# A decoder layer on one core: scratch for the attention probabilities written in four permuting transfers and read back in one

## The chip, the core and the metric

One NeuronCore of one Trainium2 chip runs the whole layer in one launch. The metric is the device time of one execution in microseconds, as the median of several runs. A profile of one further execution was taken; all rows below are from it.

## The reference

Inputs are x (4 x 256 x 512, float32), a context (4 x 64 x 512) and the weights. Three blocks follow each other, each with a residual and a layer norm behind it:

```
attn = einsum('ds,td->st', w1, w2) * sparse_mask
x = layernorm(x + gelu(einsum('bds,st->bdt', x, attn) + b2))

q = rope(x @ wq)            # 32 heads of 128
k = rope(ctx @ wk); v = ctx @ wv      # 8 heads, each for 4 query heads
p = softmax(q k^T / sqrt(128) + mask)    # 64 keys
x = layernorm(x + (p v) @ wo)

routing = softmax(mean(x[:, 107:-1]) @ router_W.T + router_b)
x = layernorm(x + x @ W.T + b + 2 * einsum(x A, B, routing))
```

## The kernel before

Five engines have an instruction list each, written out by hand, in a fixed order; semaphores order the work between them. float32 products are made in three passes of a shorter format, for which every operand is split into a high part (a copy on ScalarE, names ending in `_hi`, line 864) and a low part (the rest, a subtraction on VectorE, line 1265, or on GpSimd, `_lo`). So a product is three matmuls (lines 352 to 354).

The part around the change is the attention. A loop of trips g = 0 to 7 runs over the 8 key heads; LAST is 7. In each trip there are four units u = 0 to 3 of 8 row tiles each (two query heads and half of the rows). For a unit TensorE makes two queries (`query`, into `bank`), ScalarE copies them (`q_copy`), VectorE and GpSimd turn them by position (`q_cos`, line 1397, `q_sin`, line 1899, `q_rot`, line 1409), TensorE makes the scores (line 460), and the softmax follows: `mask_scores`, `row_max`, `shift` (line 1435) on VectorE, `exps` on ScalarE, `row_sum` (line 1440), `row_inverse` (line 1444) on VectorE, `probs` (line 1905) on GpSimd. Trip g works on the third and fourth unit (u = 2, 3) of trip g - 1 and on the first and second of its own.

The probabilities of a unit have to be transposed before they meet the values. VectorE's transpose (`pt_turn`, line 1449) turns only within blocks of 32 x 32, so the blocks have to change places first. That goes by way of a scratch in DRAM, `SAVE`, with two places (u even, u odd). SyncE issues it, in `spread`: it waits for the probabilities (`p_done`), issues one write of SM, 128 rows of 2 KB; then it waits until the unit before has left the one buffer PB (`pt_turned`), and until the write has landed; then it issues four reads into a quarter of PB's rows each, in pieces of 32 numbers (128 bytes). `pt_turn` waits for all four (64 counts of `pt_in`) and turns PB into SM; ScalarE's `pt_hi` and GpSimd's `pt_lo` (line 1911) split the result for TensorE's `attend`.

SyncE's order in a trip: first query weights of the next trip (`load_wq(g + 1, 0)`), `spread` of units 2 and 3 of the trip before, output weights, key and value weights, a piece of the feed-forward weights (trips 1 to 5), second query weights (`load_wq(g + 1, 1)`), `spread` of units 0 and 1. Each load waits until its buffer's content has been split.

Other places that are named below: `accumulate` (line 1472) adds an attention tile from its bank to X, and TensorE waits for it before it uses the bank again; TensorE's `keys(g + 1)` waits in its bank for `q_rot(g, 2, 0)`; in trip 7, which has no `keys`, `attend` follows at once. `v_lo` splits the values of a trip (VTl), `k_cos` (line 1385) begins the rotation of the keys; the next trip's first query takes the bank that it reads.

Of the kernel before, what the change touches and what calls it, by code (L numbers as in the profile page):

```python
# [8 lines left out]
F32 = mybir.dt.float32  # L9
# [6 lines left out]
P = 128  # L16
# [15 lines left out]
def decoder_layer(nc, x, ctx_in, amask, w1, w2, b2, smask, wq, wk, wv, wo, fW, fb, fA, fB, rW, rb, rope, out):  # L32
# [13 lines left out]
    HALF = 512  # L46
# [10 lines left out]
    with ExitStack() as es:  # L57
# [23 lines left out]
        SM = sb("SM", [P, 2, HALF])  # L81
        PTh, PTl = (sb(f"PT{s}", [P, 2, 2, HALF], F32R) for s in "hl")
        PB = sb("PB", [P, HALF])
        SAVE = nc.dram_tensor("probs_save", (2, P, HALF), F32, kind="Internal").ap()
        MSK = sb("MSK", [P, NT, KS])
        COS = sb("COS", [P, S])
        SIN = sb("SIN", [P, S])
# [29 lines left out]
        at_mm at_masked at_hi at_lo_even at_lo_odd y_mm gelu_done x_added ln_stats ln_mean ln_guess ln_newton ln_out eps_set ln_first ln_step ln_recip ln_pool out_done out_even  # L117
        bias_zero wq_hi wq_lo wo_hi wo_lo wkv_hi wkv_lo k_mm k_sw k_cos k_sin k_add k_rot v_mm v_hi v_lo
        q_mm q_cp q_cos q_sin q_rot s_mm s_masked s_max s_sub s_exp s_sum s_inv p_done
        p_saved pt_in pt_turned t_mm pt_hi pt_lo pt_hi_last pt_lo_last vw_mm vw_hi vw_lo vw_raw vw_split half_hi half_raw half_lo half_split pv_mm  # L120
        ft_in ft_turned f_hi f_lo tile_sum mean_out lg_mm lg_step lg_exp r_out rt_mm rt_out tt_mm ts_out ts_hi ts_lo
        fy_mm fy_out bias_in s_begun""".split()
        sm = {n: sem(n) for n in names}
# [130 lines left out]
        def _(sp):  # L254
# [34 lines left out]
                for part, src in ff_blocks(piece):  # L289
                    load(part, src, "ft_in")  # L290

            def spread(g, u):

                n = UNITS * g + u
                sp.wait_ge(sm["p_done"], n + 1)
                load(SAVE[u % 2], SM[:, u % 2, :], "p_saved")
                if n > 0:
                    sp.wait_ge(sm["pt_turned"], n)
                sp.wait_ge(sm["p_saved"], 16 * (n + 1))
                for i in range(4):  # L300
                    src = SAVE[u % 2].rearrange("(j r) (t i s) -> i r t j s", r=32, i=4, s=32)
                    load(PB[32 * i:32 * i + 32, :].rearrange("r (t j s) -> r t j s", t=4, s=32), src[i], "pt_in")

            load_wq(0, 0)
            sp.wait_ge(sm["w1_lo_first"], 1)
# [11 lines left out]
            for g in range(HKV - 1):  # L317
                sp.wait_ge(sm["wq_lo"], G * (g + 1))
                load_wq(g + 1, 0)
                if g > 0:  # L320
                    spread(g - 1, 2)
                    spread(g - 1, 3)
                sp.wait_ge(sm["wo_lo"], G * (g + 1))
                load_wo(g + 1)
                if g + 2 < HKV:
                    sp.wait_ge(sm["wkv_lo"], 2 * (g + 2))
                    load_kv(g + 2)
                if 0 < g < PIECES:
                    sp.wait_ge(sm["ft_turned"], g)
                    load_piece(g)  # L330
                sp.wait_ge(sm["wq_lo"], G * (g + 1) + 2)
                load_wq(g + 1, 1)
                spread(g, 0)
                spread(g, 1)
            for u in (2, 3):
                spread(LAST - 1, u)
            spread(LAST, 0)
            sp.wait_ge(sm["wo_lo"], HKV * G)
            load(WOr[:, 3, :], fb.rearrange("(a n) -> a n", a=1).broadcast_to([P, D]), "fb_in")
            for t in range(NT - 1):  # L340
# [521 lines left out]
        def _(act):  # L862
# [270 lines left out]
            with act.Fori(1, LAST) as g:  # L1133
                q_copy(g, 0, 0)
                vw_hi(g - 1, 5, 6)
                pt_hi(g - 1, 0)
                wq_hi(g, 2)
                wq_hi(g, 3)
                vw_hi(g - 1, 6, 7)
                v_hi(g)  # L1140
                vw_hi(g - 1, 7, 3)
                pt_hi(g - 1, 1)
                q_copy(g, 0, 1)
                exps(g - 1, 2)
                k_spread(g)
                wo_hi(g, 1)
                wo_hi(g, 2)
                exps(g - 1, 3)
                q_copy(g, 1, 0)
                wo_hi(g, 3)  # L1150
                wkv_hi(g + 1)
                q_copy(g, 1, 1)
                vw_hi(g, 0, 6)
                q_copy(g, 2, 0)
                pt_hi(g - 1, 2)
                vw_hi(g, 1, 7)
                q_copy(g, 2, 1)
                pt_hi(g - 1, 3)
                wq_hi(g + 1, 0)
                wq_hi(g + 1, 1)  # L1160
                vw_hi(g, 2, 3)
                exps(g, 0)
                q_copy(g, 3, 0)
                exps(g, 1)
                vw_hi(g, 3, 6)
                k_swap(g + 1)
                q_copy(g, 3, 1)
                vw_hi(g, 4, 3)
                wo_hi(g + 1, 0)
# [21 lines left out]
            pt_hi(LAST - 1, 2)  # L1191
            vw_hi(LAST, 1, 7)
            q_copy(LAST, 2, 1)
            pt_hi(LAST - 1, 3)
            vw_hi(LAST, 2, 3)
            exps(LAST, 0)
            q_copy(LAST, 3, 0)
            exps(LAST, 1)
# [64 lines left out]
        def _(dve):  # L1263
# [181 lines left out]

            def pt_turn(g, u):

                dve.wait_ge(sm["pt_in"], 64 * (UNITS * g + u + 1))
                dve.transpose(SM[:, u % 2, :], PB[:, :]).then_inc(sm["pt_turned"], 1)  # L1449

            def pt_lo_last(u):
# [215 lines left out]
            for g in range(1, LAST):  # L1667
# [33 lines left out]
                row_max(g, 0)  # L1701
                mask_scores(g, 1)
                vw_lo(g, 1, 7)
                pt_turn(g - 1, 3)
                q_cos(g, 2, 1)
                row_max(g, 1)
                q_rot(g, 2, 0)
                q_rot(g, 2, 1)
                shift(g, 0)
# [4 lines left out]
                row_inverse(g, 0)  # L1714
                vw_lo(g, 3, 6)
                row_sum(g, 1)
                k_cos(g + 1)
                row_inverse(g, 1)
                accumulate(g - 1, 4)
                accumulate(g - 1, 5)  # L1720
                q_cos(g, 3, 1)
                accumulate(g - 1, 6)
# [37 lines left out]
            row_max(LAST, 0)  # L1760
            mask_scores(LAST, 1)
            vw_lo(LAST, 1, 7)
            pt_turn(LAST - 1, 3)
            q_cos(LAST, 2, 1)
            row_max(LAST, 1)
            q_rot(LAST, 2, 0)
            q_rot(LAST, 2, 1)
            shift(LAST, 0)
# [365 lines left out]
```

## Time and profile before

| | |
|---|---|
| median of 3 runs | 475.96 us (474.62 to 476.73) |
| the profiled execution | 477.86 us |
| its span, first to last instruction | 476.1 us |
| TensorE matmuls busy | 460.5 us (97%) |
| VectorE busy | 391.3 us (82%) |
| GpSimd busy | 312.8 us (66%) |
| ScalarE busy | 273.2 us (57%) |
| mean granted TensorE clock | 0.996 |
| writes to the scratch | 29 of 256 KB |
| reads back | 116 of 64 KB |

Busy time of an engine is the time in which it carries out instructions; a stretch of 46 us is about one trip. In the views, PE is TensorE, DVE VectorE, ACT ScalarE, POOL GpSimd and SP SyncE. SPq lines are DMA issues: their time is that of the issue, not of the transfer. Matmuls overlap in these records, so a busy TensorE may still lose time between two starts.

### The profile page before, as it was taken

To read this page: it belongs to the slowest core of one execution; us is meant where nothing else is said; L and a number is where in the kernel's file an instruction comes from. 1 tells how busy PE (TensorE), PEld (TensorE's weight loads), DVE (VectorE), ACT (ScalarE), POOL (GpSimd) and SP (SyncE) were. 2 spreads that over 40 slices of the span, in tenths; PEclk is the share of its full clock that TensorE was granted. 3 is DMA by queue.
4 is the path that set the end of the run, shared out by engine and by line. 5 is a ranking of instruction groups with operands and counts; after the bars stand their busy time and mean duration, and the time that the engine had idled before them with its cause. 6 is when DMAs were issued, how large, how long until landed. Compare 5 with 4: busy or idle time off the path is not lost.

```text
span 476.1 us, 10793 instructions
## 1 busy us (share of the span) xinstructions
PE 460.5 (97%) x4056; PEld 378.9 (80%) x4056; DVE 391.3 (82%) x705; ACT 273.2 (57%) x483; POOL 312.8 (66%) x337
## 2 busy tenths in 40 slices
PE   8999999989999999999999999999999999999995
PEld 7877887868878878888888788878877887777874
DVE  2678788698799879988897889888888887998656
ACT  4573647474648364836573666447644743796535
POOL 3387645488658866876787669675966584777604
PEclk9999999989999999999999999999999999999999
DMA  8956200422831383147314731574154112200004
GB/s 266 349 181 120 85 1 1 112 67 73 215 85 49 79 229 68 45 90 219 66 64 95 194 68 65 123 164 98 40 149 110 23 33 58 67 2 1 1 1 176
DMA packets 113077, 46.80 MB, mean 98 GB/s; under 512 B 83097, under 2 KB 101785, under 8 KB 113050
## 3 DMA queue, kind: packets, MB, share of 16 engines
q1 hardware_dynamic: 113050, 46.47, 37.8%
q8 instruction: 14, 0.23, 0.2%
q14 instruction: 13, 0.11, 0.1%
HBM read 36.75 MB, written 9.70 MB: 98 GB/s over the span
## 4 chain that ended last, share of the span: by engine, by line
PE 49%; DVE 11%; POOL 11%; issue 10%; DMA 7%; SPq 6%; ACT 5%; POOLq 0%; ACTq 0%; DVEq 0%
PE bank L352 15%; PE bank L354 14%; PE bank L353 14%; SPq L256 5%; PE bank L460 4%; POOL QS L1899 4%; DMA PB<-probs_save 3%; POOL WQl L1865 3%; DMA probs_save<-SM 2%; ACT VWh L864 2%; PE bank L358 2%; DVE VWl L1265 2%; DVE QR L1409 1%; DMA WQr<-in_L_xattn_wq_dram 1%; DVE SU L1440 1%
## 5 line engine op out<-in xcount | busy, mean ns | idle before, releaser
L1899 POOL TENSOR_TENSOR QS<-QS,SIN 128x512 f32<-128x512 f32 x64 | 83.1, 1298 | 48.9 <-ACT QS L864 47.8
L864 ACT ACTIVATE VWh<-bank 64x512 fp32r<-64x512 f32 x128 | 75.9, 593 | 54.9 <-PE bank L354 53.2
L352 PE MATMUL bank<-XTh,WQh 128*128 128x512 f32 x256 | 100.6, 393 | 2.3 <-DVE VTl L1265 2.3
L354 PE MATMUL bank<-XTh,WQl 128*128 128x512 f32 x256 | 100.2, 392 | 0.0
L353 PE MATMUL bank<-XTl,WQh 128*128 128x512 f32 x256 | 100.2, 391 | 0.0
L1265 DVE TENSOR_TENSOR VWl<-bank,VWh 64x512 fp32r<-64x512 f32 x120 | 82.2, 685 | 16.6 <-ACT VWh L864 14.9
L864 ACT ACTIVATE QS<-bank 128x512 f32<-128x512 f32 x64 | 38.2, 597 | 48.1 <-PE bank L354 47.7
L1911 POOL TENSOR_TENSOR PTl<-SM,PTh 128x512 fp32r<-128x512 f32 x29 | 37.6, 1296 | 35.2 <-ACT PTh L864 35.2
L352 PEld LDWEIGHTS bank<-XTh,WQh 128*128 128x128 f32 x256 | 48.2, 188 | 13.0 <-POOL WQl L1865 2.7
L354 PEld LDWEIGHTS bank<-XTh,WQl 128*128 128x128 f32 x256 | 48.3, 189 | 10.2
L353 PEld LDWEIGHTS bank<-XTl,WQh 128*128 128x128 f32 x256 | 48.4, 189 | 10.0
L352 PE MATMUL bank<-VWh,PTh 128*128 128x512 f32 x128 | 52.0, 406 | 3.2 <-DVE X L1472 0.9
L1397 DVE TENSOR_TENSOR bank<-bank,COS 128x512 f32<-128x512 f32 x64 | 44.5, 695 | 8.1 <-ACT QS L864 7.1
L353 PE MATMUL bank<-VWl,PTh 128*128 128x512 f32 x128 | 50.2, 392 | 0.0
L354 PE MATMUL bank<-VWh,PTl 128*128 128x512 f32 x128 | 49.9, 390 | 0.0
L1905 POOL TENSOR_TENSOR SM<-SM,RI 128x512 f32<-128x512 f32 x30 | 31.4, 1046 | 25.6 <-DVE RI L1444 25.6
L1409 DVE TENSOR_TENSOR QR<-bank,QS 128x512 f32<-128x512 f32 x64 | 41.3, 682 | 1.4 <-DVE bank L1397 0.4
L1472 DVE TENSOR_TENSOR X<-X,bank 128x512 f32<-128x512 f32 x64 | 42.3, 668 | 0.1
L1865 POOL TENSOR_TENSOR WQl<-WQr,WQh 128x512 fp32r<-128x512 f32 x32 | 41.2, 1306 | 1.3 <-ACT WQh L864 1.1
L1875 POOL TENSOR_TENSOR WOl<-WOr,WOh 128x512 fp32r<-128x512 f32 x32 | 40.9, 1302 | 0.1
L460 PEld LDWEIGHTS bank<-KK,QR 64*64 64x64 f32 x2048 | 31.6, 135 | 6.7 <-issue 6.7
L864 ACT ACTIVATE PTh<-SM 128x512 fp32r<-128x512 f32 x29 | 18.3, 632 | 28.7 <-DVE SM L1449 28.3
(181 smaller groups left out, 976.8 us busy)
## 6 DMA issues: line engine op xcount, KB each, us to landing
WQr<-in_L_xattn_wq_dram SPq DMA_DIRECT2D x16, 512.0 KB, 3.9
WOr<-in_L_xattn_wo_dram SPq DMA_DIRECT2D x8, 1024.0 KB, 6.2
probs_save<-SM SPq DMA_DIRECT2D x29, 256.0 KB, 2.6
PB<-probs_save SPq DMA_DIRECT2D x116, 64.0 KB, 2.7
KVr<-in_L_xattn_wk_dram SPq DMA_DIRECT2D x8, 256.0 KB, 6.3
KVr<-in_L_xattn_wv_dram SPq DMA_DIRECT2D x8, 256.0 KB, 6.8
out_dram<-X SPq DMA_DIRECT2D x8, 256.0 KB, 2.0
X<-in_x_dram SPq DMA_DIRECT2D x3, 512.0 KB, 10.1
```

Of the source, the lines that this page charges most:

```text
L352: pe.matmul(o, lh, rh, start=start, stop=False)
L353: pe.matmul(o, lh, rl, start=False, stop=False)
L354: return pe.matmul(o, ll, rh, start=False, stop=stop)
L460: m = pe.matmul(s_tiles(u)[part, a, t, :], QR[head, u % 2, f, t * P + part.start:t * P + part.stop], KK[head, b, f, :], start=f == 0, stop ...
L864: return act.activation(o, i, ACT.Copy)
L1265: return dve.tensor_tensor(o, i, f32(hi), ALU.subtract)
L1397: dve.tensor_tensor(q, q, by_pos(COS, 2, S), ALU.mult).then_inc(sm["q_cos"], 1)
L1409: dve.tensor_tensor(QR[:, u % 2, f, :], bank[:, q_bank(u, f), :], QS[:, u % 2, 1 - f, :], ALU.add if f else ALU.subtract).then_inc(sm["q_r ...
L1472: dve.tensor_tensor(X[:, t, :], X[:, t, :], bank[:, a_bank(g, t), :], ALU.add)\
L1865: pool.tensor_tensor(wq_split(WQl, h), wq_raw(h), f32(wq_split(WQh, h)), ALU.subtract)\
L1875: pool.tensor_tensor(WOl[:, h, :], WOr[:, h, :], f32(WOh[:, h, :]), ALU.subtract)\
L1899: pool.tensor_tensor(q, q, SIN[:, :].unsqueeze(1).broadcast_to([P, 2, S]), ALU.mult)\
```

## The change

Before, the blocks change places in the reads; after, in the writes. `spread` is divided into `save` and `fetch`. `save` issues four writes, one for each 32 rows of SM, that put pieces of 32 numbers in the order in which PB needs them; `fetch` is one read in pieces of 128 numbers (512 bytes). The two places of the scratch get a semaphore each. For units 2 and 3 of a trip SyncE issues both `save`s before the two `fetch`es. In the first trip the first unit's `save` and `fetch` go ahead of the wait and the load of the second query weights.

Three orders change with it. ScalarE does `vw_hi(g, 2, 3)` ahead of `pt_hi(g - 1, 3)` and of two weight copies. VectorE does `pt_turn(g - 1, 3)` two operations later, after `q_cos(g, 2, 1)` and `row_max(g, 1)`. VectorE does `accumulate(g - 1, 4)` directly after the row sum, then the inverse, then `k_cos(g + 1)`, in trips 1 to 6.

```diff
-        SAVE = nc.dram_tensor("probs_save", (2, P, HALF), F32, kind="Internal").ap()
+        SAVE = nc.dram_tensor("probs_save", (2, P * HALF), F32, kind="Internal").ap()
...
-            def spread(g, u):
+            def save(g, u):
                 n = UNITS * g + u
                 sp.wait_ge(sm["p_done"], n + 1)
-                load(SAVE[u % 2], SM[:, u % 2, :], "p_saved")
+                if n > 1:
+                    sp.wait_ge(sm["pt_turned"], n - 1)
+                dst = SAVE[u % 2].rearrange("(k r j s) -> j r k s", k=16, r=32, j=4)
+                for j in range(4):
+                    load(dst[j], SM[32 * j:32 * j + 32, u % 2, :].rearrange("r (k s) -> r k s", s=32), ("even_saved", "odd_saved")[u % 2])
+
+            def fetch(g, u):
+                n = UNITS * g + u
                 if n > 0:
                     sp.wait_ge(sm["pt_turned"], n)
-                sp.wait_ge(sm["p_saved"], 16 * (n + 1))
-                for i in range(4):
-                    src = SAVE[u % 2].rearrange("(j r) (t i s) -> i r t j s", r=32, i=4, s=32)
-                    load(PB[32 * i:32 * i + 32, :].rearrange("r (t j s) -> r t j s", t=4, s=32), src[i], "pt_in")
+                sp.wait_ge(sm[("even_saved", "odd_saved")[u % 2]], 64 * (n // 2 + 1))
+                load(PB[:, :].rearrange("p (t c) -> p t c", t=4), SAVE[u % 2].rearrange("(t p c) -> p t c", t=4, p=P), "pt_in")
...
                 if g > 0:
-                    spread(g - 1, 2)
-                    spread(g - 1, 3)
+                    save(g - 1, 2)
+                    save(g - 1, 3)
+                    fetch(g - 1, 2)
+                    fetch(g - 1, 3)
...
+                if g == 0:
+                    save(0, 0)
+                    fetch(0, 0)
                 sp.wait_ge(sm["wq_lo"], G * (g + 1) + 2)
                 load_wq(g + 1, 1)
-                spread(g, 0)
-                spread(g, 1)
+                if g > 0:
+                    save(g, 0)
+                    fetch(g, 0)
+                save(g, 1)
+                fetch(g, 1)
...
+                vw_hi(g, 2, 3)
                 pt_hi(g - 1, 3)
                 wq_hi(g + 1, 0)
                 wq_hi(g + 1, 1)
-                vw_hi(g, 2, 3)
...
-                dve.wait_ge(sm["pt_in"], 64 * (UNITS * g + u + 1))
+                dve.wait_ge(sm["pt_in"], 16 * (UNITS * g + u + 1))
...
-                pt_turn(g - 1, 3)
                 q_cos(g, 2, 1)
                 row_max(g, 1)
+                pt_turn(g - 1, 3)
...
                 row_sum(g, 1)
+                accumulate(g - 1, 4)
+                row_inverse(g, 1)
                 k_cos(g + 1)
-                row_inverse(g, 1)
-                accumulate(g - 1, 4)
                 accumulate(g - 1, 5)
```

The last trip, which is written out behind the loop, has the same changes on SyncE (saves and fetches), on ScalarE and of `pt_turn`; its accumulation stood ahead of the inverse before.

## Rows read from the trace of the kernel before

**Rows 1.** TensorE's waits: line, releaser, total us, times, longest us.
```profile
PE bank L352 <- DVE VTl L1265: 2.3, 1, 2.3
...
PE bank L352 <- DVE X L1472: 0.9, 5, 0.2
...
PE bank L352 <- DVE QR L1409: 0.7, 3, 0.4
```

**Rows 2.** Order of time, TensorE: start us, us, operation [idle before, releaser].
```profile
99.00 0.49 PE L352 MATMUL bank<-XTh,WQh 128*128 128x512 f32 x1 [2.27 <-DVE VTl L1265]
...
263.06 0.39 PE L353 MATMUL bank<-WOl,VTh 128*128 128x512 f32 x1
263.28 0.39 PE L354 MATMUL bank<-WOh,VTl 128*128 128x512 f32 x1
263.85 0.38 PE L352 MATMUL bank<-CTh,KVh 128*128 128x256 f32 x1 [0.17 <-DVE QR L1409]
...
272.74 0.50 PE L352 MATMUL bank<-VWh,PTh 128*128 128x512 f32 x1 [0.18 <-DVE X L1472]
...
403.75 0.47 PE L352 MATMUL bank<-VWh,PTh 128*128 128x512 f32 x1 [0.81 <-issue]
```

**Rows 3.** Stretch 99.0 to 103.6: us, engines' busy time, granted clock, DMA.
```profile
99.00:103.60 4.60, 4.60 (x14) 3.63 (x15) 4.48 (x8) 3.99 (x9) 3.36 (x3) 0.65 0.40 118
```

**Rows 4.** Order of time, GpSimd, first trip.
```profile
80.45 1.04 POOL L1905 TENSOR_TENSOR SM<-SM,RI 128x512 f32<-128x512 f32 x1
...
88.29 1.04 POOL L1905 TENSOR_TENSOR SM<-SM,RI 128x512 f32<-128x512 f32 x1 [1.04 <-DVE RI L1444]
...
95.88 2.52 POOL L1865 TENSOR_TENSOR WQl<-WQr,WQh 128x512 fp32r<-128x512 f32 x2
```

**Rows 5.** Order of time, SyncE's DMA issues: start, us of the issues.
```profile
37.01 2.27 SPq L256 DMA_DIRECT2D FT<-in_L_ffn_W_dram  x4
...
82.78 0.37 SPq L256 DMA_DIRECT2D WQr<-in_L_xattn_wq_dram  x1
83.19 0.51 SPq L256 DMA_DIRECT2D probs_save<-SM  x1
87.71 2.72 SPq L256 DMA_DIRECT2D PB<-probs_save  x4
...
248.48 0.33 SPq L256 DMA_DIRECT2D probs_save<-SM  x1
250.54 2.60 SPq L256 DMA_DIRECT2D PB<-probs_save  x4
```

**Rows 6.** Order of time, VectorE, first trip.
```profile
93.16 0.71 DVE L1449 STREAM_TRANSPOSE SM<-PB 128x512 f32<-128x512 f32 x1 [4.40 <-DMA PB<-probs_save]
...
98.46 0.41 DVE L1265 TENSOR_TENSOR VTl<-bank,VTh 128x256 fp32r<-128x256 f32 x1
98.79 0.70 DVE L1449 STREAM_TRANSPOSE SM<-PB 128x512 f32<-128x512 f32 x1
```

**Rows 7.** Order of time, VectorE, trip 4.
```profile
255.24 0.71 DVE L1449 STREAM_TRANSPOSE SM<-PB 128x512 f32<-128x512 f32 x1
...
261.09 0.71 DVE L1449 STREAM_TRANSPOSE SM<-PB 128x512 f32<-128x512 f32 x1 [1.57 <-DMA PB<-probs_save]
...
263.04 1.28 DVE L1409 TENSOR_TENSOR QR<-bank,QS 128x512 f32<-128x512 f32 x2
...
271.60 0.42 DVE L1385 TENSOR_TENSOR KC<-bank,COS 128x256 f32<-128x256 f32 x1
...
272.05 1.23 DVE L1472 TENSOR_TENSOR X<-X,bank 128x512 f32<-128x512 f32 x2
```

**Rows 8.** DMA of two stretches: packets, MB, engine share; issue, KB, us to landing.
```profile
q1 hardware_dynamic: 768, 0.10, 25.3%
...
KVr<-in_L_xattn_wk_dram SPq DMA_DIRECT2D x1, 256.0 KB, 2.7
KVr<-in_L_xattn_wv_dram SPq DMA_DIRECT2D x1, 256.0 KB, 3.1
```

## What the change will do to the time

> **What bounds the kernel now.** I began with the engine table of the page: TensorE is busy for 97% of the span, no other engine for over 82%. So the first question is what TensorE still waits for, and the second view was its waits [rows 1]. Three of them lie where the change works: 2.3 us once for the low half of the values (line 1265), 0.9 us in five waits for accumulations (line 1472), 0.7 us in three waits for a query rotation (line 1409). The third view was TensorE's order of time at these places [rows 2]. One thing has to be learned there: the idle number is too small. A matmul has 0.39 us, but the next one starts 0.22 us later (263.06 to 263.28); the rotation's wait stretches this step to 0.57 us, which is 0.34 us lost where 0.17 is printed as idle. So each wait costs 0.17 us more than its number: 2.3 becomes 2.4, 0.9 becomes 0.9 + 5 x 0.17 = 1.7, 0.7 becomes 0.7 + 3 x 0.17 = 1.2, and the last trip's 0.81, at 403.75 [rows 2], becomes 1.0. Behind the longest wait the granted clock fell: 0.65 on the mean from 99.0 to 103.6 [rows 3], that is 1.0 with a part at the lower of the two levels; 4.6 x 0.35 = 1.6 us of work were lost there.
>
> So there are some 2.4 + 1.6 us in the first trip and 1.7 + 1.2 + 1.0 us in later places; everything else of the 476 us is work that the change leaves alone. The fourth view was the order of time of VectorE, GpSimd and the DMA issues around these places [rows 4 to 7].
>
> **Part 1, the first trip.** What starts the 2.4 us: VectorE stood 4.40 us before the first unit's turn at 93.16 [rows 6], and the values' low half (98.46) comes 5.30 us behind that turn in VectorE's fixed order. The turn waited for this chain: the probabilities were done at 80.45 + 1.04 = 81.49 [rows 4], their write was issued only at 83.19, behind a weight load (82.78) that had to wait for a split weight; the write landed 4.5 us later, at 87.71, behind that load's 512 KB; then came four reads in 2.72 us [rows 5].
>
> After the change the write goes ahead of that load. Four quarter writes are issued from 81.5. Their step is not in the trace; the nearest rows are reads with the same pattern of 128-byte pieces: four in 2.27 us (the feed-forward piece at 37.01) and four in 2.60 us (the reads back at 250.54) [rows 5], so 0.57 to 0.65 us each, and I take 0.61. The last one starts at 83.3. A whole write took 2.06 us to land (248.48 to 250.54 [rows 5]); so the read is issued at about 85.5 to 86.5. One read of 512-byte pieces, 256 KB: the same shape landed in 2.7 us alone and in 3.1 us behind another load [rows 8]. So the turn starts at about 89, some 4 us earlier than 93.16. Only 2.4 are needed for TensorE's wait to vanish.
>
> But the second unit's turn is then the next limit. Its probabilities are done at 88.29 + 1.04 = 89.33 [rows 4]; the last quarter starts 1.8 us later, lands 2.1 us (the whole write above) to 2.7 us (the shape in [rows 8]) after that, and the read needs 2.7 to 3.1: 89.33 + 1.8 + 2.4 + 2.8 = 96.3 instead of the 98.79 of now [rows 6]. VectorE works in order, so all of the trip behind it (rotations, shifts, the third unit's probabilities) comes 2.4 us earlier and no more. TensorE's wait and its slow stretch, 4.0 us together, give back 2.4 us; the rest returns as small waits. **Term: -2.4 us**, ends -1.0 (write and read 1.4 us slower) and -3.2.
>
> The displaced load: it is issued at about 86.4 instead of 82.78. Behind it stand two copies on ScalarE and the two subtractions on GpSimd that took 2.52 us from 95.88 [rows 4], and TensorE wants them at 99.00 - 2.4 = 96.6. The load of now needs at most 4.9 us (82.78 to 87.71, when the write behind it had landed too), so it is there by 91.3; with 1 us for the first copy the subtractions end at 94.8: some 2 us of cover. If the cover goes, each us over it costs one.
>
> **Part 2, the accumulation ahead of the key product and the inverse.** In trips 1 to 6 it starts at the row sum's end instead of 0.45 us later (the key product at 271.60, the accumulation at 272.05 [rows 7]). TensorE lost 0.18 + 0.17 us there, at 272.74 [rows 2]. 0.45 covers that. The inverse and the key product come 0.2 and 0.8 us later: the inverse is hidden by the rotations that GpSimd has to do around the same unit, the key product by the last attention tile and a value matmul that TensorE does before the next trip's query needs the bank. Without that cover they would cost these times. **Term: -1.7 us**; ends 0 and -2.0 (a sixth wait too short for the list).
>
> **Part 3, third and fourth unit, every trip.** Trip 4 stands for all. Now: write at 248.48, four reads from 250.54 [rows 5], third turn at 255.24 without a wait, fourth turn at 261.09 after 1.57 us of waiting for its data, then two operations, then the rotation at 263.04 [rows 7] that TensorE wants 0.34 us earlier. After: eight quarter writes are issued one behind the other before the third unit's read, because the fourth unit's writes now stand ahead of it. So the third turn's data come 8 steps and one landing after 248.48: 8 x 0.57 + 2.7 = 7.2 us at best, 8 x 0.65 + 3.1 = 8.3 us at worst, 7.8 us taken; now the turn starts 6.76 us after (255.24). VectorE gets a **new wait** of 0.5 to 1.5 us, 1.0 taken. The fourth turn is moved behind the two operations, and its one read (issued right after the third turn, about 3 us to land) is there long before VectorE comes to it, some 5.5 us after the third turn. So its 1.57 us of waiting go: the rotation starts 1.57 - 1.0 = 0.55 us earlier, over the 0.34 needed. **Term: -1.2 us** for the rotation's three waits. The limit is sharp: with the third turn's data at 6.76 + 1.57 - 0.34 = 8.0 us nothing is lost, and each us beyond stalls TensorE in trips 2 to 6, and the first and the last too: some 7 us in all. At the worst end, 8.3 us, this takes back 2.
>
> The moved value copy on ScalarE fills an idle time in front of the fourth turn's copy. The first and second units exchange one issue and four for four and one: the same SyncE time, nothing late. In the last trip TensorE's 1.0 us hangs on that fourth turn; it now stands behind two operations, and these eat what the read gains: taken at **0**, ends -1.0 and +0.9.
>
> **The Trainium skill on part 3.** Rows first: 768 packets, nearly all reads of 128 bytes, took 25.3% of 16 engines in a stretch of 2.4 us [rows 8], 13 ns each; a quarter is 32 packets on an engine, 0.4 us, under the 0.61 us of its issue, so issuing sets the pace. "DMA: Bandwidth & Descriptors", section Specifications, wants at least 512 bytes for line rate and says that smaller transfers are read, modified and written. No run here shows a write of 128 bytes; by it rival B holds instead of the term above.
>
> **Sum.** -2.4 - 1.7 - 1.2 + 0 = -5.3 us. The profiled execution took 477.86 us (span 476.1, 1.8 around it): it becomes 472.6. It lies 1.9 us over the median of the runs, 475.96, and I put the same difference there: **470.7 us**. With the ends of the steps: 468.5 to 473.7.
>
> **Rivals.** A: the third turn's data come at 8.3 to 8.9 us (issues at the slow step, landing behind eight others). Then part 3 costs 2 to 6 us against the terms of parts 1 and 2: 474 to 478, no change that can be told. For: 4.5 us landings behind full queues [rows 5]; against: these stood behind 512 KB in 1 KB rows, here 512 KB are spread over 5 us. 16 in 100. B, the other side: 128-byte writes take twice the time of the reads, 26 ns. Eight quarters then occupy an engine for 8 x 32 x 26 ns = 6.7 us from about 1 us after the first issue; the read follows them and is there at some 9.5 us. That is 1.5 us over the limit: 7 x 1.5 = 10.5 us lost, against -5.3: **481 us**. It decides above 9.1 us. For: nothing in the trace forbids it; against: the whole write lands in 2.06 us, the quickest of all transfers. 15 in 100. C: the displaced load eats the first trip's gain, 470.7 + 2.4 = 473.1: 8 in 100.
>
> **How the numbers follow.** Forecast 59, A 16, B 15, C 8, and 2 for still more gain. Half of C is counted as no change, for what the displaced load may cost beyond the gain. Faster by over 0.5% (under 473.6; about what a measurement of this kernel can tell from no change): 0.65; within: 0.20; slower: 0.15. The range leaves out B and the top of A: 468.5 to 477.8.
>
> **What would show it.** TensorE's waits: the 2.3 for line 1265 gone, the granted clock 1.0 through the first trip; no more waits for line 1472 in the loop; those for line 1409 gone, or, if rivals A or B hold, in every trip. VectorE: a wait of about 1 us before the third turn of each trip, and none before the fourth. DMA issues: the step of the quarter writes (0.57 to 0.65), and the time from the eighth to the third turn. Wrong would be made most easily by that new wait: it has 0.2 us to spare.

## The result, and the profile after

| | before | after |
|---|---|---|
| median, in one series of runs | 475.67 us (474.62 to 476.73) | 468.59 us (468.05 to 469.60) |
| ratio | | 0.9853, interval 0.9836 to 0.9870 |
| the profiled execution | 477.86 us | 468.26 us |
| its span | 476.1 us | 466.4 us |

The change makes the kernel 7.1 us faster. Forecast were 470.7 us and a gain of 5.3. The profiled execution of before lay 2.2 us over its median, that of after 0.3 under its own; so the two traces differ by 9.6 us, and what is read from them below adds up to that, not to 7.1.

The page of the changed kernel: the span, the engines (busy us, share, instructions), the queue's packets, and two DMA issues (count, KB, median us to landing).

```profile
span 466.4 us, 10820 instructions
...
PE 456.1 (98%) x4056; PEld 379.6 (81%) x4056; DVE 391.0 (84%) x705; ACT 273.8 (59%) x483; POOL 312.7 (67%) x337
...
HBM read 36.75 MB, written 9.70 MB: 100 GB/s over the span
...
probs_save<-SM SPq DMA_DIRECT2D x116, 64.0 KB, 1.9
PB<-probs_save SPq DMA_DIRECT2D x29, 256.0 KB, 2.8
```

TensorE's waits in the changed kernel. The three of [rows 1] are gone. Of the three longest that are left, the "issue" stands in the last trip; the other two the kernel before has too, with 1.5 and 0.9 us:

```profile
PE bank L390 <- POOL ID L2005: 1.5, 1, 1.5
PE bank L369 <- POOL VWl L1941: 0.9, 1, 0.9
PE bank L369 <- issue: 0.7, 1, 0.7
```

TensorE's order of time, at the places of [rows 2]:

```profile
96.29 0.39 PE L369 MATMUL bank<-XTh,WQh 128*128 128x512 f32 x1
...
219.84 0.39 PE L369 MATMUL bank<-VWh,PTh 128*128 128x512 f32 x1
...
256.81 0.39 PE L371 MATMUL bank<-WOh,VTl 128*128 128x512 f32 x1
257.04 0.28 PE L369 MATMUL bank<-CTh,KVh 128*128 128x256 f32 x1
...
265.30 0.39 PE L369 MATMUL bank<-VWh,PTh 128*128 128x512 f32 x1
...
394.33 0.47 PE L369 MATMUL bank<-VWh,PTh 128*128 128x512 f32 x1 [0.75 <-issue]
```

All but the one at 219.84 are matmuls of [rows 2], and the difference of the two starts is what the changed kernel has gained by then: 2.71 us at the first trip's stall (99.00 against 96.29), 6.47 ahead of the key product of trip 4 (263.28 against 256.81), 6.81 at that product, 7.44 at the accumulation's place (272.74 against 265.30), 9.42 in the last trip (403.75 against 394.33). Such differences show a loss whole, the restart behind a wait included, where the list of waits shows only its idle part. From 219.84 to 265.30 there is no wait left: 45.46 us, one trip.

The stretch of [rows 3], in the changed kernel, is at full clock (1.00; busy times of the engines, granted clock, DMA share, packets):

```profile
99.00:103.60 4.60, 4.59 (x20) 3.47 (x20) 4.54 (x8) 3.15 (x8) 4.60 (x4) 1.00 0.01 4
```

Two more rows of the kernel before, TensorE's order of time, show what lies behind a wait. The first is the end of that stretch, the second the matmul that follows the accumulation's wait at 272.74:

```profile
103.91 0.40 PE L354 MATMUL bank<-VWh,PTl 128*128 128x512 f32 x1
...
273.08 0.40 PE L353 MATMUL bank<-VWl,PTh 128*128 128x512 f32 x1
```

The first one's counterpart starts at 99.48, so the lead has grown from 2.71 to 4.43 us in the stretch at the mixed clock; 0.3 of that goes again until 106.4, and 0.35 had been there before the attention, in the start-up. The first trip is worth **3.8 us**. The second follows the stalled matmul after 0.34 us; a step without a wait is 0.23.

SyncE's DMA issues in the changed kernel, first trip and trip 4:

```profile
81.23 1.95 SPq L256 DMA_DIRECT2D probs_save<-SM  x4
84.62 0.38 SPq L256 DMA_DIRECT2D PB<-probs_save  x1
85.04 0.51 SPq L256 DMA_DIRECT2D WQr<-in_L_xattn_wq_dram  x1
89.07 2.53 SPq L256 DMA_DIRECT2D probs_save<-SM  x4
...
242.01 4.31 SPq L256 DMA_DIRECT2D probs_save<-SM  x8
246.43 3.92 SPq L256 DMA_DIRECT2D PB<-probs_save  x2
```

VectorE in the same places; the transposes are the turns of the first unit, the second, the third and the fourth:

```profile
88.40 0.70 DVE L1466 STREAM_TRANSPOSE SM<-PB 128x512 f32<-128x512 f32 x1
...
95.84 0.71 DVE L1466 STREAM_TRANSPOSE SM<-PB 128x512 f32<-128x512 f32 x1 [0.70 <-DMA PB<-probs_save]
...
249.23 0.71 DVE L1466 STREAM_TRANSPOSE SM<-PB 128x512 f32<-128x512 f32 x1 [0.39 <-DMA PB<-probs_save]
...
255.13 0.70 DVE L1466 STREAM_TRANSPOSE SM<-PB 128x512 f32<-128x512 f32 x1
255.76 1.25 DVE L1426 TENSOR_TENSOR QR<-bank,QS 128x512 f32<-128x512 f32 x2
```

Eight quarter writes take 4.31 us to issue. The third turn comes 7.22 us after the first of them (249.23 - 242.01) with a new wait of 0.39, and the fourth waits for nothing. The rotation at 255.76 stands 1.28 us ahead of the keys that want it (257.04), against 0.81 before, where the keys were held up [rows 2, 7]: a reserve of 0.47 us.

### The profile page after: what moved, and what is told of

Its sections match the earlier page's. It is cut to its first block, busy times and chain, and to the rows that moved or that the text cites. A ratio compares the mean times of both kernels' runs of the same rounds, so it can differ in the third digit from the quotient of the medians.

```text
span 466.4 us, 10820 instructions
## 1 busy us (share of the span) xinstructions
PE 456.1 (98%) x4056; PEld 379.6 (81%) x4056; DVE 391.0 (84%) x705; ACT 273.8 (59%) x483; POOL 312.7 (67%) x337
## 4 chain that ended last, share of the span: by engine, by line
PE 83%; DVE 5%; SPq 4%; ACT 3%; DMA 2%; issue 2%; POOL 2%; POOLq 0%; ACTq 0%
PE bank L369 25%; PE bank L371 24%; PE bank L370 24%; PE bank L477 7%; SPq L256 3%; DMA WOr<-in_L_xattn_wo_dram 2%; PE bank L375 2%; DVE QR L1426 1%; ACT VWh L881 1%; DVE VWl L1282 1%; POOL QS L1916 0%; SPq L260 0%; SPq L259 0%; DVE X L1386 0%; ACT WQr L881 0%
## 5 line engine op out<-in xcount | busy, mean ns | idle before, releaser
L369 PE MATMUL bank<-VWh,PTh 128*128 128x512 f32 x128 | 50.5, 394 | 2.1 <-POOL VWl L1941 0.9
L477 PE MATMUL bank<-KK,QR 64*64 64x64 f32 x2048 | 34.0, 220 | 0.3 <-DVE QR L1426 0.3
```

The costliest lines, as they stand in the source:

```text
L369: pe.matmul(o, lh, rh, start=start, stop=False)
L477: m = pe.matmul(s_tiles(u)[part, a, t, :], QR[head, u % 2, f, t * P + part.start:t * P + part.stop], KK[head, b, f, :], start=f == 0, stop ...
```

## The experiments

The change has three parts: the form of the transfers, the place of the first unit's transfer, and the orders on the engines. My account was that each part removes its own wait: the place removes the first trip's stall, the moved turn and accumulation those of the loop. The rival account is that the transfers' new form alone removes them all, since the data are there earlier everywhere. The runs come in three series, each measured beside runs of the kernel before on one chip: 477.69 us in the first (e1 to e4), 477.23 in the second (e0, after_again, e8, e9), 475.30 in the third (after_third, e7, e10, e11).

**e1, the place alone.** The kernel before, with the old transfers, and the first unit ahead of the load.

```diff
+                if g == 0:
+                    spread(0, 0)
                 sp.wait_ge(sm["wq_lo"], G * (g + 1) + 2)
                 load_wq(g + 1, 1)
-                spread(g, 0)
+                if g > 0:
+                    spread(g, 0)
```

> The kernel before, with one edit: the first unit's write and its four reads (old form) are issued ahead of the load of the second query weights in the first trip. Theory P (the place in SyncE's queue caused the first trip's stall): the write is issued at 81.5 and lands 2.1 us later, the fourth read at 85.6, the turn starts at about 88.6 instead of 93.2; TensorE's 2.3 us wait for the values' low half is gone and the clock stays at 1.0; 3.3 to 3.8 us less than before if the runs of before all have the slow clock stretch, about 2 less if they mostly don't. Rival F (the form of the transfers did it): four reads behind the write still take until 91 or later, and at most 1 us is gained.

475.15 us (473.22 to 476.62), ratio 0.9931 (0.9906 to 0.9957): 2.5 us faster. The wait for VTl is gone and the clock in the stretch of [rows 3] is 1.00. But two new waits stand behind it, in TensorE's order of time:

```profile
100.02 0.49 PE L355 MATMUL bank<-VWh,PTh 128*128 128x512 f32 x1 [1.29 <-POOL PTl L1914]
...
123.25 0.38 PE L355 MATMUL bank<-CTh,KVh 128*128 128x256 f32 x1 [1.20 <-DVE QR L1412]
```

The first comes from VectorE's turn of the second unit, at 97.05 after 2.36 us of waiting: its four reads were issued only at 91.95, since its write, issued at 88.63, took 3.3 us to land (2.06 at 248.48 [rows 5]). The displaced load was under way until 89.8, and from 89.25 to 90.42 a 16 KB packet of the queue that the profile calls instruction; the last 8 of the write's 128 rows moved only after that, between 90.4 and 91.5. How much of the wait belongs to the load and how much to the packet is not shown. The second comes from the fourth unit's turn, at 120.48 after 2.50 us of waiting: its four reads, issued from 114.85 on, landed only at 120.46. So with the old transfers the second unit is the next limit, as the prediction had it for the new ones, and then the fourth; they take part of the gain back.

**e2, the orders alone.** The kernel before with the three orders of the change; transfers and places as before.

```diff
-                pt_turn(g - 1, 3)
                 q_cos(g, 2, 1)
                 row_max(g, 1)
+                pt_turn(g - 1, 3)
...
+                accumulate(g - 1, 4)
+                row_inverse(g, 1)
                 k_cos(g + 1)
-                row_inverse(g, 1)
-                accumulate(g - 1, 4)
...
+                vw_hi(g, 2, 3)
                 pt_hi(g - 1, 3)
```

> The kernel before, with the three new orders on ScalarE and VectorE alone (accumulation ahead, fourth turn behind two operations, value copy ahead); all transfers and their places as before. Theory A (each part removes its own waits): the accumulation's waits go, and the rotation's too, since the two operations fill VectorE's wait for the fourth unit's data: 3.5 to 5 us less. Rival T (the fourth turn is bound by its data, so the new transfers are needed for the rotation): only the accumulation's 2.7 us or less are gained, and the three waits at the keys' matmuls stay. The first trip's 2.3 us wait and the slow clock stretch stay in either.

472.32 us (471.28 to 473.59), ratio 0.9878 (0.9861 to 0.9896): 5.4 us faster. Of TensorE's waits, those of [rows 1] for accumulations and rotations have left the list, and the first trip's has stayed:

```profile
PE bank L352 <- DVE VTl L1265: 2.8, 2, 2.6
```

VectorE in trip 4 of this kernel:

```profile
259.43 0.70 DVE L1449 STREAM_TRANSPOSE SM<-PB 128x512 f32<-128x512 f32 x1
```

The fourth turn waits for nothing, although its data come by the old four reads. So the loop's gain needs no new transfers.

**e3, the transfers alone.** The kernel before with `save` and `fetch` of the change, both saves ahead of the fetches; the first unit behind the load, and the old orders.

```diff
-                    spread(g - 1, 2)
-                    spread(g - 1, 3)
+                    save(g - 1, 2)
+                    save(g - 1, 3)
+                    fetch(g - 1, 2)
+                    fetch(g - 1, 3)
...
                 load_wq(g + 1, 1)
-                spread(g, 0)
-                spread(g, 1)
+                save(g, 0)
+                fetch(g, 0)
+                save(g, 1)
+                fetch(g, 1)
```

> The kernel before, with the new transfers alone, the third and fourth unit's writes ahead of the reads; the first unit at its old place behind the load, all orders on ScalarE and VectorE as before. Theory A: the fourth turn comes 1 us earlier, the rotation's three waits go (1.6 us), the accumulation's waits stay (2.7 us): 1.5 to 2 us less. Rival S (VectorE's earlier place at the fourth turn carries on to the accumulation): the accumulation's waits shrink as well, and 3 to 4.5 us are gained. The first trip's 2.3 us wait stays or is a little longer.

468.59 us (467.64 to 468.88), ratio 0.9801 (0.9785 to 0.9817): 9.1 us faster. Of TensorE's waits at the places of the change two short ones are left, one in the first trip and one in the second:

```profile
PE bank L365 <- DVE VTl L1278: 0.3, 1, 0.3
...
PE bank L365 <- DVE X L1485: 0.2, 1, 0.2
```

The second is the one accumulation that still waits, although all of them stand at their old place behind the key product. In trip 4 VectorE's accumulation and TensorE's matmul behind it in e3, and VectorE's accumulation in the changed kernel:

```profile
266.11 1.23 DVE L1485 TENSOR_TENSOR X<-X,bank 128x512 f32<-128x512 f32 x2
```
```profile
267.00 0.39 PE L365 MATMUL bank<-VWh,PTh 128*128 128x512 f32 x1
```
```profile
264.27 0.69 DVE L1489 TENSOR_TENSOR X<-X,bank 128x512 f32<-128x512 f32 x1
```

It begins 0.89 us ahead of the matmul here, 1.03 us in the changed kernel (265.30), and 0.69 us in the kernel before, where TensorE had to wait (272.05 [rows 7], 272.74 [rows 2]). So VectorE's being earlier in the trip is enough for these waits to go.

SyncE's issues and VectorE's turn in the first trip:

```profile
82.66 0.37 SPq L256 DMA_DIRECT2D WQr<-in_L_xattn_wq_dram  x1
83.08 2.38 SPq L256 DMA_DIRECT2D probs_save<-SM  x4
...
88.11 0.38 SPq L256 DMA_DIRECT2D PB<-probs_save  x1
```
```profile
91.14 0.71 DVE L1462 STREAM_TRANSPOSE SM<-PB 128x512 f32<-128x512 f32 x1 [2.48 <-DMA PB<-probs_save]
```

Behind the load, as before; and yet the turn is 2.02 us earlier than 93.16 [rows 6], because the one read lands sooner than four reads that take 2.72 us to issue [rows 5]. That is nearly the whole of the 2.4 us of TensorE's wait.

**e4, the changed kernel without its place.** The first unit's `save` and `fetch` back behind the load.

```diff
-                if g == 0:
-                    save(0, 0)
-                    fetch(0, 0)
                 sp.wait_ge(sm["wq_lo"], G * (g + 1) + 2)
                 load_wq(g + 1, 1)
-                if g > 0:
-                    save(g, 0)
-                    fetch(g, 0)
+                save(g, 0)
+                fetch(g, 0)
```

> The changed kernel, with the first unit's writes and read back at their old place behind the load of the second query weights. Theory P: the first turn comes at 93 or later, TensorE's 2.3 us wait and the slow clock stretch return: 3.8 us more than the changed kernel (about 472.4), or 2 more if the slow stretch is not in every run. Rival F: the new form alone keeps the first trip short, within 1 us of the changed kernel.

468.76 us (468.45 to 469.74), ratio 0.9814 (0.9795 to 0.9832). The first turn is at 90.94 instead of 88.40; TensorE's wait for VTl is 0.4 us, with no lower clock behind it (1.00 from 99.0 to 103.6). So once the transfers have the new form, the place is worth 0.6 us in the trace (the wait and its restart; 0.9 with what follows until 103), and nothing that the times show: 8.9 us under the kernel before here, 7 to 8 for the changed kernel in the other series. e4 is e3 with the orders of the change added, and the two differ by 0.2 us: the orders add nothing to the new transfers either. The three parts by themselves are worth 2.5, 5.4 and 9.1 us, 17 in all, where together they bring 7 to 8: they remove the same waits. The 9.1 is of another series than the 7 to 8, so it does not show that the other two parts cost time.

**e0, the kernel before once more**, unedited, to see which of its waits are the same in a second execution.

> The kernel before, unedited, profiled once more on this chip. Theory 1: the 2.3 us wait of the first trip and the slow stretch of the clock behind it are there again, as in the first profile. Rival: they come and go between executions, and the time with them; then the first trip's gain varies by 1.6 us.

476.94 us (476.23 to 478.90), ratio 1.0001 (0.9981 to 1.0020). The first trip's wait and the accumulations' are as in [rows 1]; the rotations' are not 0.7 us in three but

```profile
PE bank L352 <- DVE QR L1409: 0.3, 1, 0.3
```

Against this trace (span 474.4 us) the changed kernel's lead is 3.8 us in the first trip again, but 4.6 in the rest where the first trace gave 5.5. The size of the loop's part goes with the execution, by about 1 us.

**after_again and after_third, the changed kernel**, unedited, beside the runs of the second and third series.

> The changed kernel itself, unedited, as the measure for the others of this call. Both theories: 7 to 9 us less than the kernel before; no waits of TensorE for the rotation or the accumulation in the loop; in the last trip 0.7 us of waiting before the fifth attention tile.

> The changed kernel, unedited, as the measure for the others of this call: 7 to 9 us less than the kernel before; in the first trip a wait of TensorE of 0 to 1 us for the second unit's low half.

469.19 us (468.38 to 469.24; ratio 0.9821, 0.9801 to 0.9841) and 468.50 us (468.31 to 469.70; ratio 0.9864, 0.9839 to 0.9888). Both traces have a wait that the first one had not. In after_again, SyncE's issues, VectorE and TensorE:

```profile
88.81 3.57 SPq L256 DMA_DIRECT2D probs_save<-SM  x4
```
```profile
96.78 0.71 DVE L1466 STREAM_TRANSPOSE SM<-PB 128x512 f32<-128x512 f32 x1 [1.91 <-DMA PB<-probs_save]
```
```profile
99.76 0.49 PE L369 MATMUL bank<-VWh,PTh 128*128 128x512 f32 x1 [0.86 <-POOL PTl L1928]
```

The second unit's four quarters take 3.57 us to issue here, 2.53 in the first trace; the first unit's take 1.95. My first thought was the load that the change puts in front of them. But it was issued at 84.76 here and landed after 4.1 us, at 88.9, when the quarters had hardly begun. One single issue makes the difference; in after_again it is the second:

```profile
89.17 2.12 SPq L256 DMA_DIRECT2D probs_save<-SM  x1
```

The DMA queues from 89.3 to 91.4 us of the same kernel (packets, MB, share of 16 engines), with one packet of the instruction queue (q8) among them:

```profile
q1 hardware_dynamic: 528, 0.07, 19.4%
q8 instruction: 1, 0.02, 4.4%
```

In the same 2.1 us the first trace has 1048 packets of the first kind, twice as many, and also one of the second; its long issue took 1.10 us. after_third has 2.12 again. So an issue of the second unit takes 0.6 to 1.6 us over its 0.49 while such a packet is under way, and 0 to 0.9 us of the first trip's gain are given back. That the packet is the cause is read from their coming together; no run moves it. In the last trip of all three executions another one comes together with an issue of 1.14, 1.52 and 1.27 us; but the third quarter write near 263 us takes 0.8 to 1.0 us in each of them with no such packet.

**e8, four more writes.** To measure the limit of part 3: four quarter writes of the mask into a spare scratch, between the saves and the fetches of the third and fourth unit, in each trip. Nothing is left out.

```diff
                     save(g - 1, 3)
+                    extra(g - 1)
                     fetch(g - 1, 2)
...
+                for j in range(4):
+                    load(dst[j], src[32 * j:32 * j + 32, :].rearrange("r (k s) -> r k s", s=32), "spare_written")
```

> The changed kernel, with four more quarter writes (of constant data, into a spare scratch) between the third and fourth unit's writes and the third unit's read, in every trip: the third turn's data come about 2 us later, 9.3 us after the first write instead of 7.3. Theory X (the limit of the prediction holds: at some 7.7 to 8.0 us the cover ends, and from there each us stalls TensorE in every trip): VectorE waits 2.4 us before the third turn, TensorE waits 1.3 to 1.6 us before the keys in trips 1 to 6 and more in the last: 9 to 11 us more than the changed kernel. Rival (later slack takes it up): at most 4 us more.

485.21 us (484.26 to 487.11), ratio 1.0177 (1.0146 to 1.0209): 16.0 us slower than the changed kernel beside it. SyncE's regular writes in trip 4 (the extra ones follow at 252.37), then VectorE's third turn there and in the last trip:

```profile
247.99 4.33 SPq L257 DMA_DIRECT2D probs_save<-SM  x8
```
```profile
257.33 0.71 DVE L1479 STREAM_TRANSPOSE SM<-PB 128x512 f32<-128x512 f32 x1 [2.51 <-DMA PB<-probs_save]
...
400.65 0.71 DVE L1479 STREAM_TRANSPOSE SM<-PB 128x512 f32<-128x512 f32 x1 [4.45 <-DMA PB<-probs_save]
```

The third turn is 9.34 us after the first write (257.33 - 247.99). TensorE's waits:

```profile
PE bank L382 <- DVE QR L1439: 7.8, 6, 2.0
...
PE bank L382 <- issue: 4.3, 1, 4.3
```

Six waits for the rotation and one of 4.3 us in the last trip. Trip 4 takes 46.98 us here (from the matmul behind one accumulation to that of the next trip) against 45.46 in the changed kernel: 1.52 us are lost, so the limit lies near 9.34 - 1.52 = 7.8 us; the reserve of the changed kernel gives 7.22 + 0.47 = 7.7. Of the 15.1 us between this trace and that of after_again, 8.4 fall to trips 2 to 6, 1.6 to what is before them, and 5.1 to the last trip, where the wait of 4.3 is followed by a stretch with a part at the lower clock level (granted clock 0.66 from 409 to 414).

**e10, two more writes**, the same with `range(2)`.

> The changed kernel, with two more quarter writes of constant data ahead of the third unit's read, in every trip: its data come at 8.3 us instead of 7.3. Theory X (the cover ends at 7.7): 0.6 us of waiting before the keys in trips 1 to 6, 5 us more than the changed kernel in all, the last trip's wait 1 us longer. Rival (the limit of 8.0 of the prediction): 0.3 us in each trip, 2 to 3 us more.

474.53 us (473.61 to 476.20), ratio 0.9990 (0.9974 to 1.0007): 6.0 us slower than the changed kernel beside it. Two extra writes of 64 KB in a trip eat the whole of what the change brings. TensorE's waits:

```profile
PE bank L382 <- DVE QR L1439: 2.2, 2, 2.0
PE bank L382 <- issue: 1.8, 1, 1.8
```

In trip 4 SyncE issues the first write at 245.66 and VectorE turns at 254.00, 8.34 us after, having waited for 1.52. Set beside e8, trip by trip (us; lost is the trip's time less the 45.46 of the changed kernel):

| trip | 2 | 3 | 4 | 5 | 6 |
|---|---|---|---|---|---|
| e8: third turn after the first write | 9.37 | 9.76 | 9.34 | 9.58 | 9.58 |
| e8: lost | 1.51 | 1.93 | 1.52 | 1.75 | 1.73 |
| e10: third turn after the first write | 8.29 | 8.25 | 8.34 | 8.33 | 8.53 |
| e10: lost | 0.47 | 0.41 | 0.50 | 0.52 | 0.70 |

In all ten, the first less the second is 7.8 to 7.9 us: that is the limit, and beyond it, as far as 1.9 us, each microsecond costs one.

**e7, in turn.** The changed kernel, with the third unit's `fetch` ahead of the fourth's `save`.

```diff
                     save(g - 1, 2)
-                    save(g - 1, 3)
                     fetch(g - 1, 2)
+                    save(g - 1, 3)
                     fetch(g - 1, 3)
```

> The changed kernel, with third and fourth unit in turn again (write, read, write, read), so that the third unit's read no longer stands behind the fourth unit's writes. Theory H (the writes ahead only cost a wait, the transfers were hidden anyway): the third turn's data are there 6.3 us after the first write instead of 7.3, VectorE's 0.4 us wait before the third turn goes, the fourth unit's read is there in time; the loop's trips take the same 45.5 us, and only the last trip gains some 0.4 us: within 0.5 us of the changed kernel. Rival W (the order of the writes carries the gain): the fourth turn waits for its data again, TensorE's waits before the keys return, 1.5 us or more over the changed kernel.

468.24 us (467.99 to 469.08), ratio 0.9863 (0.9841 to 0.9885): the same as after_third, 468.50. The third turn comes 6.7 us after the first write and does not wait; TensorE's trips take 45.46 us as in the changed kernel. So the fourth unit's writes ahead of the third's read carry nothing. They only cost VectorE its new wait, and half of the reserve up to the limit of 7.8 us.

**e9, the last trip's turn back.** The changed kernel, with the last trip's fourth turn where it was before.

```diff
+            pt_turn(LAST - 1, 3)
             q_cos(LAST, 2, 1)
             row_max(LAST, 1)
-            pt_turn(LAST - 1, 3)
```

> The changed kernel, with the fourth turn of the last trip back ahead of the two operations. Theory L (there the turn's data are there long before VectorE comes to it, and in the last trip no keys matmul lies between, so the attention tile waits for the turn's low half): the 0.7 us wait goes and the rotation's later place costs nothing, 0.8 us less than the changed kernel (0.2%). Rival: the scores of the last trip's third unit then wait for the rotation and shift, and nothing is gained.

467.84 us (467.57 to 468.97), ratio 0.9804 (0.9782 to 0.9826), 1.35 us under after_again. The "issue" wait of 0.7 us is gone from TensorE's list.

**e11, both together**: e7 and e9, which spoke for a kernel better than either.

> The changed kernel, with third and fourth unit in turn and with the last trip's fourth turn ahead of the two operations. Theory H with L: the last trip's 0.7 us wait goes: 0.8 to 1.2 us less than the changed kernel. Rival: the fourth turn in the last trip then waits for its data, since its write stands behind the third unit's read, and nothing is gained over the changed kernel.

467.63 us (467.47 to 468.18), ratio 0.9850 (0.9829 to 0.9871); the changed kernel beside it, 468.50, had no run under 468.31, so 0.9 us are gained, though the two ratios' intervals overlap. TensorE in the last trip, the place of 394.33 above, now without a wait:

```profile
393.45 0.39 PE L371 MATMUL bank<-WOh,VTl 128*128 128x512 f32 x1
393.67 0.47 PE L369 MATMUL bank<-VWh,PTh 128*128 128x512 f32 x1
```

## Why the prediction was right or wrong

The direction was right, and the time lies in the range, 0.1 us from its low end. The size was 2.1 us short (470.7 against 468.59), and more by the traces: 5.3 forecast, 9.6 found, of which 0.35 in the start-up belongs to no part of the change. That the time still lies in the range is in part luck: the best ends of the terms add up to 7.4 us, where the two traces of the kernel before give 9.3 and 8.4 and the medians 7.1. The upper end of the steps, 473.7, was added up too low: with the 2 us of part 3 and the 0.9 of the last trip, which the prediction names, it is 476.7, still within the range.

| term | forecast | in the traces |
|---|---|---|
| first trip | -2.4 | -3.8 |
| accumulations | -1.7 | -3.6 |
| rotations | -1.2 | -1.6 |
| last trip | 0 | -0.3 |

**The first trip: the step that failed** is "the second unit's turn is then the next limit", by which "all of the trip behind it comes 2.4 us earlier and no more". The turn came at 95.84, near the 96.3 of the sum and 2.95 us earlier than before. But VectorE's later work had slack, and TensorE got back the stall and its stretch at the mixed clock nearly whole (4.0 us). What was taken for a certain loss is a wait that some executions have: none in the first trace, 0.86 us in after_again, 0.8 in after_third. The cause was taken wrongly, too: the prediction gave the gain to the place in SyncE's queue. e3 and e4 have the old place and wait only 0.3 to 0.4 us there; one read in place of four is nearly enough. e1 shows that the place would do as well where the form is not changed, at the price of two other waits. The first turn was forecast at about 89 and came at 88.40.

**The accumulations** were mis-sized because the price of a wait was. Its own step costs 0.36 us, as forecast (0.18 + 0.17). But the next matmul starts 0.11 us late, too (0.34 us behind the stalled one, at 273.08, where a step is 0.23), and in the tile before another 0.10 to 0.18 goes. That is 0.6 a time, and there were six of them, with the one too short for the list. The mechanism, 0.45 us of cover by going ahead of the key product, is possible but not shown by itself: e2 has only the orders, and no wait for line 1472 is left, but the later turn is one of these orders; and e3, with the accumulation at its old place, has one such wait left of six. No run moves the accumulation alone.

**The rotations** were right in mechanism, with each link a little off: a step of the quarter writes was forecast at 0.57 to 0.65 us and took 0.49 on the median; the third turn's data were forecast at 7.8 us and came at 7.2; the new wait was forecast at 1.0 and was 0.4 to 0.5 in trips 2 to 7. So the fourth turn's data did come early enough, and the waits are gone. The restart behind each, 0.10 us, was left out of the term as in the accumulations. The limit, put at 8.0 us, is 7.8. e8's data, 1.5 to 1.9 us beyond it, cost as much a trip, and e10's, 0.4 to 0.7 us beyond it, did too, restarts included. In the first trip that has a third unit before it e10's data came only after 9.97 us, and there it cost 2.2. What the term did not see is that the new form gives more than it needs: e2 removes the same waits with the old transfers, e3 with the old orders, e7 without the exchange of writes and reads.

**The last trip** was put at 0, with the reason that the two operations in front of the turn eat what the read gains. That held to 0.3 us, and e9 shows the two sides of it: 0.7 us of wait are the price of these two operations.

**The rivals.** A (data at 8.3 to 8.9 us) is what e10 brings about, and its price, no change that can be told, is what e10 measured: 0.999. It did not happen in the change itself, since issuing was quicker than the reads of [rows 5]. B (128-byte writes at twice the reads' time) did not hold. The DMA queue in 2.9 us of trip 4 of the changed kernel, from 243.5 to 246.4, when quarter writes alone are under way (packets, MB, share of 16 engines):

```profile
q1 hardware_dynamic: 2632, 0.33, 65.6%
```

2.9 us x 16 x 0.656 / 2632 = 11.6 ns for a packet, against 13 for the reads [rows 8] and the 26 that B needed. The Trainium skill, "DMA: Bandwidth & Descriptors", section Specifications, says of transfers under 512 bytes that they are read, modified and written; here these writes show no extra time over reads of the same size. C (the displaced load eats the gain) did not hold either: TensorE has no wait for that load's subtractions, and the load had landed before the second unit's writes slowed.

**Open.** That the place and the orders together, with the old transfers, would bring all of the change is what 2.5 + 5.4 suggests; it was not tried. Nor is it shown why the rotations' waits vary between executions of the kernel before, or what code it is that is loaded at 89 us.

## What to carry to other kernels

Price a wait by the starts of the same matmul in a stretch with and without it: the idle number showed 0.18 us where 0.6 were lost. When three edits remove the same waits, their gains do not add: try each alone before giving a gain to one of them, as the smallest set may do it all. And look for what an order costs in reserve: the writes ahead of the reads carried nothing and took half of it, and 128 KB more in a trip took the whole gain.

## What the runs showed of the hardware that was not expected

- A DMA that scatters 64 KB into 512 pieces of 128 bytes is issued in 0.49 us on the median and lands in 1.9; before, 256 KB in rows of 2 KB landed in 2.6 on the median, a gather of 64 KB in pieces of 128 bytes took 0.65 us to issue (2.60 for four [rows 5]). So permuting in the write was the cheaper side here.
- A DMA issue of 0.49 us can take 2.12 us where a 16 KB packet of the instruction queue is on its way, and little moves until it is over: 528 packets in 2.1 us, where 2632 went in 2.9 us in trip 4. Only 33 of the 528 moved from 90.2 to 91.4 us, and a packet of that queue was under way from 89.39 to 90.88. A quarter write has 512 packets, a sixteenth of them is 32, and the 8 late rows of e1 are a sixteenth of 128, too. So it looks as if one of the 16 DMA engines was held and its share came late; that is not shown, as no row tells which engine carries a packet. The Trainium skill, "Runtime: NRT & Kernel Launch", section Instruction fetch mechanics, says that an engine's instructions are refilled in blocks of 16 KiB by a DMA queue of its own; the 14 packets of that queue carry 0.23 MB in the changed kernel, which agrees with that size.
- The clock's lower level does not follow the length of the wait alone. In e10, two stretches behind waits of TensorE, one of 2.03 us at 123.08 and one of 1.81 us at 400.78:

```profile
122.50:127.00 4.50, 3.92 (x23) 3.51 (x24) 4.46 (x8) 3.02 (x6) 3.80 (x3) 1.00 0.73 157
401.60:406.00 4.40, 4.40 (x73) 3.40 (x72) 3.81 (x8) 2.90 (x6) 3.15 (x3) 0.61 0.18 32
```

The shorter wait was followed by a part at 1.2 GHz, the longer one not. What tells them apart is not shown here.
